# A language-model tower: the separate product table is given up, and set-up work changes its place

## The edit

`ptab` and its writes go. Tiles 12 to 15 gather their product rows from the wide tables, seen as rows of 128 elements (row index times 9, plus 8); their last gather moves from step 7 of round 0 to step 0 of round 1, behind the rotation. Tiles 16 to 23, gathered in round 1, take all four positions with wide gathers, where the first two were two gathers each. The maxima are split over steps 3 to 5 of round 0, partly behind the tower's last sum of the step, and TensorE turns them in step 6. The tower's low halves and scans go ahead of the low-rank sums and halves in some steps.

```diff
-EARLY_PROJECTED = {5: [0], 6: [1], 7: [2, 3]}
+EARLY_PROJECTED = {(0, 5): [0], (0, 6): [1], (0, 7): [2], (1, 0): [3]}
-APART = 3 * STEPS
+APART = 2 * STEPS
@@ rows_out (sync): the writes of ptab and the waits on them go
-                    sp.dma_start(ptab[512 * b:512 * b + 512, :].rearrange("(t p) d -> p t d", p=P), pt_rows[b % 2]).then_inc(s_ptd[b % 2], 16)
@@ projected (gpsimd)
-                gather(G[:, t % RING, VOCAB:WIDE], ptab[0:(q + 1) * (VOCAB + 1), :], idx_sb[:, t, q:q + 1], s_gp[t % STEPS])
+                if q < 2:
+                    gather(G[:, t % RING, VOCAB:WIDE], comb_lo.rearrange("r (c d) -> (r c) d", d=DIM), idx_part[:, t - 12, q:q + 1], s_gp[t % STEPS])
+                else:
+                    gather(G[:, t % RING, VOCAB:WIDE], comb_hi.rearrange("r (c d) -> (r c) d", d=DIM), idx_part[:, t - 12, q:q + 1], s_gp[t % STEPS])
@@ body (gpsimd), behind the rotation
+                    if r.n == 1:
+                        first_projected()
@@ body (scalar)
-                    for i in r.lora_early(k):
-                        dense_high(i)
...
+                    if k == 0:
+                        for i in r.lora_early(k):
+                            dense_high(i)
...
+                    if k > 0:
+                        for i in r.lora_early(k):
+                            dense_high(i)
@@ body (tensor)
+                    if r.first and k == 6:
+                        pe.wait_ge(s_max, 3)
+                        turn_max(dmaxp)
...
-                    if r.first and k == 5:
-                        pe.wait_ge(s_max, 3)
-                        turn_max(dmaxp)
@@ body (vector), end and k == 0
-                        for i in r.lora_early(k):
-                            lora_sum(i)
                         low_halves(True, False)
                         for i in r.lora_early(k):
-                            lora_low(i)
+                            lora_sum(i)
                         if r.n == 1:
                             ones()
                         if layers:
                             scans()
+                        for i in r.lora_early(k):
+                            lora_low(i)
@@ body (vector), other steps
+                        if not r.ffn_first(k):
+                            low_halves(True, True)
+                        if r.first and k == 6:
                             dense_scale()
                         for i in r.lora_early(k):
                             lora_sum(i)
-                        if not r.ffn_first(k):
-                            low_halves(True, True)
+                        if layers:
+                            scans()
                         for i in r.lora_early(k):
                             lora_low(i)
-                        if layers:
-                            scans()
...
                             if k == 4:
-                                largest_lora_b()
+                                largest_lora_b(0)
                             if k == 5:
-                                largest_lora_a()
-                                for q in range(VC // 2):
-                                    largest_dense(q)
-                                V.tensor_reduce(dmaxp[:, 0:1], wpart, AX.X, ALU.max, apply_absolute_value=True).then_inc(s_max, 1)
+                                centred_lora_a()
...
                         if ffn:
                             ffn_sum()
+                        if r.first and k == 3:
+                            largest_bias()
+                            largest_lora_b(1)
+                            largest_dense(0)
+                            largest_dense(1)
+                        if r.first and k == 5:
+                            largest_lora_a()
+                            largest_dense(2)
+                            largest_dense(3)
+                            V.tensor_reduce(dmaxp[:, 0:1], wpart, AX.X, ALU.max, apply_absolute_value=True).then_inc(s_max, 1)
```

## The computation

```python
# token table: four context positions, VOCAB=1024, rows 4*(1024+1)
logits = b
for k in range(4):
    logits = logits + Wt[k][x[..., k]]        # (16, 512, 1024)
h = logits
# tower on the normalised rows, DIM=128, 4 layers, 16 sequences of 512
t = layernorm(h) @ Win.T + bin
for l in range(4):
    y = silu(ln1(t)); y = sconv(y)            # complex exponential scan
    t = t + y * sc_lin
    y = silu(ln2(t) @ W1.T + b1) @ W2.T + b2
    t = t + y
h = h + ln(t) @ Wout.T + bout
# dense layer with 16 low-rank updates added to its weight
z = layernorm(h)
out = h + z @ W.T + bias + sum_e w[e] * (z @ A[e].T) @ Bf[e].T
```

## Where the time went without the edit

| | |
|---|---|
| median of three runs | 1676.73 us (1673.44 to 1677.34) |
| the profiled execution | 1676.57 us, span 1674.7 us |
| TensorE busy (matmul) | 1516.4 us, 91% |
| VectorE busy | 1344.2 us, 80% |
| GpSimd busy | 942.6 us, 56% |
| ScalarE busy | 528.5 us, 32% |
| gathers from the separate product table | 32 |
| gathers from `comb_hi`, `comb_lo`, the token table | 96, 80, 80 |

### Its profile

How to read it: one execution, slowest core, us unless ns; L and a number is a source line. 1 busy time by engine, 2 the same in 40 slices (tenths; PEclk the granted TensorE clock), 3 DMA queues, 4 the chain that set the end, 5 groups by cost and what they waited for, 6 DMA issues and landing times.

```text
span 1674.7 us, 21317 instructions
## 1 busy us (share of the span) xinstructions
PE 1516.4 (91%) x6963; PEld 784.7 (47%) x6963; DVE 1344.2 (80%) x3224; ACT 528.5 (32%) x714; POOL 942.6 (56%) x973
## 2 busy tenths in 40 slices
PE   3389876789999999999999999999999999999999
PEld 3354443344544455445544554455545544455444
DVE  7565476787888988988899889988898899888443
ACT  3213232243333333333334333333333333222200
POOL 5734465647886666666666666666657664222000
PEclk9789988989999999999999999999999999999999
DMA  9979999617786677667775777577847782000001
GB/s 228 225 225 294 291 253 301 187 31 128 140 150 114 128 140 155 121 122 153 144 133 95 154 141 148 107 139 140 166 92 141 141 160 54 26 26 26 32 38 51
DMA packets 84911, 231.82 MB, mean 138 GB/s; under 512 B 9017, under 2 KB 21569, under 8 KB 83905
## 3 DMA queue, kind: packets, MB, share of 16 engines
q0 software_dynamic: 41472, 147.87, 49.8%
q1 hardware_dynamic: 41600, 79.45, 13.1%
q10 hardware_dynamic: 1728, 3.15, 0.5%
HBM read 192.68 MB, written 54.55 MB: 148 GB/s over the span
## 4 chain that ended last, share of the span: by engine, by line
PE 53%; DVE 15%; POOL 11%; DMA 10%; issue 8%; ACT 3%; SPq 0%; POOLq 0%; DVEq 0%; ACTq 0%
PE TF L950 8%; PE FO L933 8%; PE FO L932 8%; PE FO L934 8%; POOL G L439 4%; DMA we<-tok_w 3%; DMA G<-comb_hi,idx_hi 3%; DMA G<-tok_wt,idx_sb 2%; PE FW L756 2%; PE TF L756 2%; PE TC L756 2%; ACT fg L716 2%; PE FO L807 2%; POOL rs_c L495 2%; PE F1a L853 2%
## 5 line engine op out<-in xcount | busy, mean ns | idle before, releaser
L932 PE MATMUL FO<-we,ezT 128*128 128x512 f16 x1024 | 389.4, 380 | 0.0
L933 PE MATMUL FO<-we,ezT 128*128 128x512 f16 x1024 | 389.4, 380 | 0.0
L934 PE MATMUL FO<-we,ezT 128*128 128x512 f16 x1024 | 389.1, 380 | 0.0
L950 PE MATMUL TF<-fg,w 128*128 128x512 f32 x512 | 240.8, 593 | 0.0
L439 POOL DMA_INDIRECT G<-comb_hi,idx_hi x96 | 156.1, 1626 | 59.0 <-DMA G<-comb_hi,idx_hi 32.8
L659 ACT ACTIVATE conv<-TC,par 128x512 f32<-128x512 f32 x64 | 49.8, 778 | 424.6 <-PE TC L756 424.6
L439 POOL DMA_INDIRECT G<-comb_lo,idx_sb x80 | 138.9, 1737 | 76.6 <-DMA G<-comb_lo,idx_sb 36.4
L1352 DVE TENSOR_TENSOR_SCAN conv<-sm,conv 128x512 f32<-128x512 f32 x128 | 173.7, 1397 | 7.8 <-POOL conv L555 7.6
L439 POOL DMA_INDIRECT G<-tok_wt,idx_sb x80 | 132.0, 1649 | 51.8 <-DMA G<-tok_wt,idx_sb 36.0
L716 ACT ACTIVATE fg<-F1a,b1p,sm 128x512 f32<-128x512 f32 x128 | 99.7, 779 | 193.7 <-PE F1a L855 193.2
L934 PEld LDWEIGHTS FO<-we,ezT 128*128 128x128 f16 x1024 | 100.5, 98 | 121.6 <-issue 1.4
(11 more groups left out here) (234 smaller groups left out, 2936.3 us busy)
## 6 DMA issues: line engine op xcount, KB each, us to landing
out<-AR SPq DMA_DIRECT2D x58, 256.0 KB, 5.0
out<-oh SPq DMA_DIRECT2D x58, 256.0 KB, 3.8
we<-tok_w SPq DMA_DIRECT2D x8, 1024.0 KB, 16.6
G<-tok_w SPq DMA_DIRECT2D x8, 1024.0 KB, 14.9
comb_hi<-tok_wt SPq DMA_DIRECT2D x8, 1024.0 KB, 28.1
comb_lo<-tok_wt SPq DMA_DIRECT2D x8, 1024.0 KB, 31.0
we<-ffn_wt SPq DMA_DIRECT2D x4, 1024.0 KB, 7.0
ptab<-AR SPq DMA_DIRECT2D x8, 256.0 KB, 8.9
```

The lines of the kernel that those rows point to most:

```text
L932: mm(FO[:, o], zh, we[:, v, 0, o], start=v == 0, stop=False)
L933: mm(FO[:, o], zh, we[:, v, 1, o], start=False, stop=False)
L934: last = mm(FO[:, o], zl, we[:, v, 0, o], start=False, stop=v == VC - 1)
L950: return mm(TF[:, :], w2[:, Lf, c, :], fg[:, c, :], start=c == 0, stop=c == FC - 1)
```

## A guess before measuring

The prediction took TensorE to set the pace from about 400 us, with idle time to win earlier, in rounds 0 and 1. Three terms sum to 14 to 15 us; less about a quarter, this gives 1665.5 us, range 1656 to 1674.

## On the chip

The kernel now needs 1.3% less time.

The changed kernel takes 1655.48 us (median of four, 1651.28 to 1655.75) against 1675.74 us before: ratio 0.9873, 95% interval 0.9855 to 0.9890. That is 20.3 us less, where 11.2 us were forecast (1665.5 from the 1676.73 us of the first three runs).

What follows compares the result with a forecast made beforehand.

Steps and rivals of the forecast that it cites:

- 5 us for the maxima: Steps 3 to 5 of round 0: about 5 us of VectorE's maxima fall into its idle gaps, the rest stays serial.
- 3.6 for the last gather: Start of round 1: moving four gathers behind the rotation lets GpSimd reach the root earlier, returning up to 3.6 us.
- 3 for the order of the halves: Start of round 1: tower's halves ahead of the last low-rank sums return about 3 us more of idle time.
- 3 for the wide gathers: Late in round 1: merging 16 product gathers takes GpSimd off the path, about 3 us of 3.80 idle.
- took a quarter off: About a quarter off the 14 to 15 us sum: transfers nearly saturated before 320 us, shorter tower may wait for rows.
- the steady part: From about 400 us on TensorE sets the pace, busy 39.55 of 40 us in 440 to 480 us.
- move everything behind it forward: Rounds 0 and 1: whatever shortens the stretches where TensorE idles brings all later work forward.
- The strongest way to the other side: Wide gathers and step 3 maxima delay GpSimd and VectorE, adding 7 or 8 us: about 1683 us; chance of slower 0.07.

## Looking back

### Why the prediction was right on the direction and wrong on the size

**The main cause.** The gain is three groups that add up: no longer writing the separate product table, the wide gathers of round 1, and the three parts on the tower's path taken together. With the table written again and unread the changed kernel took 1660.41 instead of 1655.48 us (4.9 us); with 16 gathers of round 1 split again 1663.10 us (7.6 us); with maxima, order of halves and last product gather all put back 1663.69 us (8.2 us). The sum is 20.7 us, the measured gain 20.3. From the other side, the tower's parts alone, with table and split gathers back, gave 1669.19 against 1676.70 us (7.5 us). A run's 95% interval reaches about 3 us to either side, so the single figures are rough. That tiles 12 to 15 now read their product rows out of the wide tables was not put back by itself; the sum leaves next to nothing for it.

The prediction added 5 us for the maxima, 3.6 for the last gather, 3 for the order of the halves and 3 for the wide gathers, and took a quarter off: 8.7 us for the three tower parts and 2.3 for the gathers. Measured were 8.2 and 7.6, and 4.9 for the table, which had no term. So the two steps that failed are the missing term and the size of the gathers' term.

**Right: faster, and set before the steady part.** Behind the start of round 2 both kernels run alike; all that was won, to within 2 us in the profiles, was won in rounds 0 and 1, which the prediction named.

**Wrong: the writes of the table had no term.** The prediction counted transfers only as a reason to take a quarter off. But in round 0 they are a source: writes of 256 KB stood between the loads of the table's blocks that TensorE needs next. Without them the products of step 3 over such a block started at 173.75 instead of 175.87 us; counted from the tower's sum of step 2 they started after 13.9 to 14.2 us in the seven profiles without the writes and after 15.6 to 15.7 in the four with them. The rest of the 4.9 us is not shown. In the kernel before these products also took 6.53 instead of 3.67 us, but there TensorE's granted clock was lower (0.50 of 175 to 180 us, against 1.00), and that does not go with the writes alone: with the table written and the gathers split they took 3.67 us too, and in three profiles without the writes 5.37. This is the first failed step: a stretch in which the transfer queue is full was treated as one that cannot be shortened, though the change removed work from that very queue.

**Wrong: the wide gathers were counted only where GpSimd was seen last.** The prediction gave them "about 3 us" late in round 1, by the idle TensorE there. Splitting them again cost 4.2 us at that end (48.2 against 44.0 us from step 6 to the next round), so that place was nearly right. But it cost 3.8 us at the start of round 1 too (51.0 against 47.2): one issue of 1.85 us more in front of a root (GpSimd's root of a norm, which the tower's step needs next), which leaves TensorE idle for 2.36 instead of 0.65 us, and then several matmuls at the lower clock. That is the second failed step: the term was sized by one place, about 3 us, and measured 7.6 over two. This place had no term, though the chain of waits of the kernel before goes through GpSimd's gathers at 375 to 380 us.

**Wrong in its parts, about right in the sum: the tower.** Of the 11.6 us that the prediction added up for the three parts, together they gave 8.2; the quarter taken off because a shorter tower may only wait for gathered rows was about right here. But the times of the parts do not add. Each put back alone gave 1653.24 (maxima), 1656.76 (last gather) and 1654.36 us (order), no measurable loss beside 1655.48; and the maxima alone, moved in the kernel before, gave 1674.96 against 1676.32 us. The prediction let what is won in one stretch move everything behind it forward. That fails at one place, the start of step 7 of round 0. In the kernel before, the root follows the statistics by 0.36 us: the tower is last, and GpSimd waits 2.78 us for it. In the changed kernel the root follows by 3.71 us: GpSimd, which in step 6 waited 11.6 us in all for rows of the token table and then issued four product gathers, is last. (It waits for such rows in the kernel before too, 9.4 us.) With the maxima back the gap is 2.47 us; with the order back the two come at the same time (0.38 us, GpSimd not waiting); with all three parts back GpSimd waits again, 2.28 us, and the gap is 0.36.

Any two of the three shortened the way from the sum of step 3 to the first root of round 1 to between 129.0 and 130.1 us; with all three it took 126.2 and 128.7 in two profiles; with none 136.4 and 136.9, and with the maxima alone 137.1. One part put back thus costs 0.3 to 3.9 us of this way, where two profiles of the same kernel differ by 2.5: the parts stand in for one another for the most part, not wholly. That the gathered rows are what keeps the third part from paying is argued from the gaps and from GpSimd's waits: with the maxima back its step 6 starts 5.2 us later, and it waits 2.4 us less for rows. No run took the wait itself away. Nor was one part tried by itself in a kernel without the written table: whether the maxima are needed at all beside the other two stays open.

**Why the maxima alone gave nothing** is read from the trace, not isolated: moved in the kernel before, they let VectorE reach the centring of a low-rank weight early, where it waits 4.34 us for its load, which stands behind the product rows in the queue. With the table no longer written the load is issued at 220 to 226 us instead of 227 to 232, and in no such run is that wait there. The way from the sum of step 3 to the root of step 6 fits: 63.7 to 65.0 us with the maxima in their old place, 58.9 to 61.2 with them moved, but 63.6 and 64.2 in the two kernels with them moved that have this wait.

**The strongest way to the other side did not happen.** The forecast's slow case had the 7 or 8 us of maxima moved to step 3 come on top. They were taken up there: VectorE's wait in step 4 fell from 7.12 to 1.38 us, and from the tower's sum of step 3 to that of step 4 the kernel before took 27.1 us, the changed one 26.7 and 28.1 in its two profiles. Nor did the wide gathers hold up any of the four stretches of rounds 0 and 1 that were measured: none is longer than before.

### What to carry to other kernels

When several parts of a change shorten the same path, put them back one at a time and all together: three parts that each cost nothing measurable to lose were worth 8 us as a group, and another engine stood right behind the one that they sped up. Where a queue is full, ask what the change takes out of that queue, in front of which transfer. When an engine issues gathers, look at what it must do behind them at every start of a round, not only where it is the busiest: one issue of 1.85 us in front of a root cost twice that. And before a longer run of matmuls in one profile is put down to a change, compare the granted clock.

### What the runs showed of the hardware that was not expected

**A tiny VectorE operation that takes as long as GpSimd's product beside it.** In the kernel before, a 3x3 operation took 2.90 us in step 6 and ended at 260.64; GpSimd's two products ended at 260.62. The timeline of the kernel before:

```profile
257.74 2.90 DVE L1098 TENSOR_SCALAR dg<-ident,dg 3x3 f32<-3x3 f32 x1
...
257.87 1.54 POOL L555 TENSOR_TENSOR conv<-conv,cosT 128x512 f32<-128x512 f32 x1
259.10 1.52 POOL L556 TENSOR_TENSOR conv<-conv,sinT 128x512 f32<-128x512 f32 x1
```

In the changed kernel the same operation came just ahead of the products and took 0.31 us, and a one-column product that came beside them took 1.00 us and ended at 250.84, GpSimd's second product at 250.81 (in the kernel before, behind the products, it took 0.16):

```profile
247.93 0.31 DVE L1106 TENSOR_SCALAR dg<-ident,dg 3x3 f32<-3x3 f32 x1
...
249.84 1.00 DVE L1425 TENSOR_TENSOR sm<-sm 128x1 f32<-128x1 f32 x1
```

The Trainium skill, page "SBUF — State Buffer", section "Who interferes with whom", has VectorE and GpSimd share a pair of ports, which the first to issue holds for a whole instruction while the other blocks; it names `tensor_scalar`, when its operands meet the conditions of a two-port mode, and a `tensor_tensor` with both inputs in SBUF beside a GpSimd instruction that reads SBUF. The ends within 0.02 and 0.03 us of each other agree with a VectorE that is blocked. The order does not: VectorE's record starts 0.13 us ahead of the first product, and it lasts through both. A small operation in a chain can thus take as long as GpSimd's work beside it: 2.90 instead of 0.31 us, and 1.00 instead of 0.16.

**The clock after a short wait.** At the start of step 2 of round 1 the kernel before had TensorE idle for 2.40 us, and then ran a row of equal matmuls first at one and then at the other clock:

```profile
382.63 0.79 PE L756 MATMUL TC<-ident,conv 128*128 128x128 f32 x4 [2.40 <-DVE conv L1192]
...
385.39 0.63 PE L933 MATMUL FO<-we,ezT 128*128 128x512 f16 x1
385.82 0.63 PE L934 MATMUL FO<-we,ezT 128*128 128x512 f16 x1
...
390.19 0.38 PE L933 MATMUL FO<-we,ezT 128*128 128x512 f16 x1
390.40 0.38 PE L934 MATMUL FO<-we,ezT 128*128 128x512 f16 x1
```

The starts are 0.43 us apart, then 0.21. The granted clock of 380 to 390 us was 0.66, of 390 to 400 it was 1.00: the lower level is 1.2, the upper 2.4 GHz. The 24 matmuls took 7.59 us (384.97 to 392.56), in the changed kernel 5.18 (367.18 to 372.36), all at the upper level after an idle time of 0.65 us; with split gathers 6.29. The Trainium skill, page "TensorE: Matmul & The Clock Gate", section "Wait — 56ns, not 53.3ns?", gives 426.7 and 215.7 ns from start to start for this size; the trace agrees. So 1.1 of the 3.8 us that the split gathers cost at the start of round 1 are clock in these matmuls, not wait. The length of the wait alone does not settle which clock follows: in round 0, with the table written and the gathers split, TensorE waited 3.71 us for a block of the table, and the eight products behind took 3.67 us at a granted clock of 1.00; in the kernel before it waited 3.59 us, and they took 6.53 us at 0.50.
